# First layer's end of an eight-core macaron block: the last expert's output is added to the sum in PSUM by TensorE

**Trace summary.** How to read it: one execution, slowest core, us unless ns; L and a number is a source line. 1 busy time by engine, 2 the same in 40 slices (tenths; PEclk the granted TensorE clock), 3 DMA queues, 4 the chain that set the end, 5 groups by cost and what they waited for, 6 DMA issues and landing times.

```text
span 214.7 us, 3422 instructions; the slowest of 8 cores (211.0 to 214.7 us)
## 1 busy us (share of the span) xinstructions
PE 206.9 (96%) x1115; PEld 151.9 (71%) x1115; DVE 151.1 (70%) x408; ACT 142.5 (66%) x271; POOL 99.6 (46%) x130
## 2 busy tenths in 40 slices
PE   5999997999999999999999999999999999999994
PEld 1577885888888888467655545677788888888884
DVE  2778538676676897998999943649568676767681
ACT  2498674767776664599977685357767776766651
POOL 5107566975754934261234352200437755764420
PEclk9999999999999999999999999999999999999999
DMA  3994059928500000000000000530037800000001
GB/s 70 294 269 150 6 130 293 308 54 264 159 23 0 0 0 3 2 2 4 1 1 1 4 3 3 170 123 3 3 75 298 297 20 0 0 0 0 0 3 49
DMA packets 16497, 16.55 MB, mean 77 GB/s; under 512 B 2016, under 2 KB 10848, under 8 KB 16480
## 3 DMA queue, kind: packets, MB, share of 16 engines
q1 hardware_dynamic: 16192, 16.33, 25.5%
q10 hardware_dynamic: 288, 0.01, 0.1%
HBM read 16.01 MB, written 0.29 MB: 76 GB/s over the span
## 4 chain that ended last, share of the span: by engine, by line
PE 78%; DVE 9%; DMA 6%; ACT 3%; issue 1%; POOL 1%; SPq 0%; ACTq 0%
PE psum L1147 19%; PE psum L1148 18%; PE psum L1149 18%; PE psum L1364 5%; PE psum L1405 4%; PE psum L1334 3%; DMA shared<-cw_dram 3%; PE psum L1387 3%; DMA x_sb<-in_L_attn_x 2%; DMA cw_dram<-cw_rows 2%; PE psum L1285 2%; PE psum L1437 1%; DVE qt L879 1%; DVE junk L1074 1%; PE psum L1417 1%
## 5 line engine op out<-in xcount | busy, mean ns | idle before, releaser
L875 DVE TENSOR_TENSOR psum<-psum,shared 128x512 f32<-128x512 f32 x62 | 43.1, 698 | 32.3 <-ACT shared L629 32.2
L629 ACT ACTIVATE shared<-psum 128x512 f32<-128x512 f32 x62 | 37.0, 600 | 35.5 <-PE psum L1149 35.5
L1147 PE MATMUL psum<-xt_hi,w_hi 128*128 128x512 f32 x126 | 50.0, 397 | 0.0
L1148 PE MATMUL psum<-xt_lo,w_hi 128*128 128x512 f32 x126 | 49.7, 395 | 0.0
L1149 PE MATMUL psum<-xt_hi,w_lo 128*128 128x512 f32 x126 | 49.7, 394 | 0.0
L879 DVE TENSOR_TENSOR qt<-psum,qt 128x512 fp32r<-128x512 f32 x62 | 42.2, 681 | 0.2 <-ACT qt L636 0.2
L485 POOL TENSOR_TENSOR w_lo<-w_raw,w_hi 128x512 fp32r<-128x512 f32 x21 | 27.1, 1294 | 30.9 <-ACT w_hi L672 30.6
L636 ACT CAST qt<-psum 128x512 fp32r<-128x512 f32 x62 | 36.1, 582 | 2.3 <-DVE psum L875 2.2
L491 POOL TENSOR_TENSOR shared<-shared 128x512 f32<-128x512 f32 x14 | 18.1, 1292 | 25.6 <-DVE shared L915 25.5
L1147 PE MATMUL psum<-qt,w_hi 128*128 128x512 f32 (+1 forms) x72 | 27.5, 382 | 1.4 <-DVE qt L879 1.4
L1147 PEld LDWEIGHTS psum<-xt_hi,w_hi 128*128 128x128 f32 x126 | 23.8, 189 | 6.3 <-issue 0.4
(11 more groups left out here) (178 smaller groups left out, 293.6 us busy)
## 6 DMA issues: line engine op xcount, KB each, us to landing
shared<-cw_dram SPq DMA_DIRECT2D x16, 256.0 KB, 7.3
w_raw<-in_L_ffn_w_gate SPq DMA_DIRECT2D x8, 256.0 KB, 5.6
w_raw<-in_L_ffn_w_up SPq DMA_DIRECT2D x8, 256.0 KB, 5.5
w_raw<-in_L_ffn_w_down SPq DMA_DIRECT2D x8, 256.0 KB, 7.1
kcat<-in_L_ffn_w_gate SPq DMA_DIRECT2D x6, 256.0 KB, 5.9
kcat<-in_L_ffn_w_up SPq DMA_DIRECT2D x6, 256.0 KB, 6.0
kcat<-in_L_ffn_w_down SPq DMA_DIRECT2D x6, 256.0 KB, 7.8
x_sb<-in_L_attn_x SPq DMA_DIRECT2D x2, 128.0 KB, 3.3
```

Of the source, the lines that this page charges most:

```text
L629: nc.scalar.activation(s_buf[:, f % 2, :], gate(n, f), ACT.Silu).then_inc(silu_done, 1)
L875: nc.vector.tensor_tensor(up(n, f), up(n, f), s_buf[:, f % 2, :], ALU.mult).then_inc(h_done, 1)
L1147: nc.tensor.matmul(o, a_hi, b_hi, start=start, stop=False)
L1148: nc.tensor.matmul(o, a_hi, b_lo, start=False, stop=False)
```

**Timings so far.**

| what | value |
|---|---|
| median of 3 runs | 216.12 us (215.89 to 216.41) |
| the profiled execution | 216.78 us, span 214.7 us on the slowest core |
| cores' spans | 211.0 to 214.7 us |
| PE / DVE / ACT / POOL busy | 96% / 70% / 66% / 46% of the span |
| granted TensorE clock | 9 tenths or more in each of the 40 slices |
| chain that ended last | PE 78%, DVE 9%, DMA 6%, ACT 3%, issue 1%, POOL 1% |

**Computes.**

```python
def ffn(x, w_router, w_gating, w_gate, w_up, w_down):       # 8 experts, F = 512
    router_probs = softmax(x @ w_router)
    gate_weights = softmax((x @ w_gating) / 0.1)
    h = silu(x @ w_gate[e]) * (x @ w_up[e])                 # per expert e
    expert_out = h @ w_down[e]
    cw = router_probs * gate_weights
    cw = cw / (cw.sum(-1) + 1e-9)
    return sum(expert_out[e] * cw[:, e])

x = x + 0.5 * ffn(layernorm(x), ...)                        # first layer
x = x + attention(layernorm(x), Wqkv, W1p, W2p, ...)        # layernorm here: no gain, no bias
x = x + 0.5 * ffn(layernorm(x), ...)                        # second layer
```

**Change tried.** At the first layer's end the addition of the last `o_tmp` to `f_acc` on GpSimd, the semaphore `f_used` and the four transposes of the sum are gone. Instead each half of `f_acc`, and later each half of `o_tmp`, is multiplied with `ident` into the same PSUM region, accumulating, right beside the products with `centre`. The products of `f_acc` for the first half stand ahead of the last `down`, those for the second half behind it and ahead of the products of `o_tmp`. The target banks become 4 and 6 instead of 4 and 5, `keep_clock` writes bank 7 instead of 6, and VectorE takes the statistics of the first half before it splits the second half.

```diff
@@ -249,8 +248,7 @@
         LT = psum[:, 5, :]
         LG = psum[:, 6, 0:NT * NR]
         CT = psum[0:NE * NT, 5, 0:P]
-        FT = [[psum[:, 4 + t // 2, P * (t % 2):P * (t % 2 + 1)] for t in range(NT)],
-              [psum[:, 2 + half, 0:2 * P].rearrange("p (t d) -> p t d", t=2) for half in range(2)]]
+        FT = [[psum[:, b, 0:2 * P].rearrange("p (t d) -> p t d", t=2) for b in banks] for banks in ((4, 6), (2, 3))]
 
         PR = [psum[:, b, :].rearrange("p (t c) -> p t c", t=2) for b in range(NT)]
         S = [psum[:, 0:2, :], psum[:, 2:4, :]]
@@ -328,7 +326,7 @@
 
         def added(n):
 
-            return n + 1 + (n + 1) // NE if n >= 0 else 0
+            return n + 1 - (n + 1) // NE
 
         def group(ap, g):
 
@@ -538,11 +536,6 @@
             low_weights(1, 1)
             low_weights(1, 2)
             experts(0)
-            for half, cols in enumerate(HALVES):
-                pool.wait_ge(f_used, half + 1)
-                pool.wait_ge(o_read, weighed(NE - 1) - (1 - half))
-                nc.gpsimd.tensor_tensor(f_acc[:, cols], f_acc[:, cols], o_tmp[:, cols], ALU.add).then_inc(o_added, 1)
-
             pool.wait_ge(var_in, 1)
             nc.gpsimd.tensor_tensor(norm.rstd[:], norm.var[:], root_power[:], ALU.pow).then_inc(rooted, 1)
 
@@ -690,7 +683,7 @@
                 act.wait_ge(projected, b + 1)
                 nc.scalar.copy(point2[:, 2 * b:2 * b + 2, :], PR[b][:, :, D + 4 * H:]).then_inc(second_in, 1)
             act.wait_ge(stats_read, 1)
-            nc.scalar.copy(x_sb[:].rearrange("p (b t) d -> p b (t d)", b=2), psum[:, 4:6, 0:2 * P]).then_inc(x_copied, 1)
+            nc.scalar.copy(x_sb[:].rearrange("p (b t) d -> p b (t d)", b=2), psum[:, 4:7:2, 0:2 * P]).then_inc(x_copied, 1)
             for b in range(2):
                 tiles = slice(2 * H * b, 2 * H * (b + 1))
                 act.wait_ge(lines_raw, b + 1)
@@ -976,12 +969,12 @@
             def centred_stats(half):
                 dve.wait_ge(f_tr, half + 1)
                 for t in (2 * half, 2 * half + 1):
-                    last = nc.vector.bn_stats(norm.stats[:, t, :], FT[0][t])
+                    last = nc.vector.bn_stats(norm.stats[:, t, :], FT[0][half][:, t % 2, :])
                 return last
 
-            for half in range(2):
-                low_xt(1, half)
+            low_xt(1, 0)
             centred_stats(0)
+            low_xt(1, 1)
             centred_stats(1).then_inc(stats_read, 1)
             dve.wait_ge(stats_read, 1)
             for t in range(NT):
@@ -1249,32 +1242,37 @@
                 for f in range(FC - LAG, FC - 1):
                     down(end - 1, f)
                 pe.wait_ge(o_added, added(end - 2))
-                finish = finish_first if layer == 0 else finish_second
-                finish(0, f_acc)
+                centred = layer == 0
+                if centred:
+                    centre_half(0, f_acc)
+                turn_half(layer, 0, f_acc)
                 down(end - 1, FC - 1)
-                finish(1, f_acc)
+                if centred:
+                    centre_half(1, f_acc)
+                turn_half(layer, 1, f_acc)
                 for half in range(2):
                     pe.wait_ge(o_read, weighed(end - 1) - (1 - half))
-                    finish(half, o_tmp)
-                if layer == 0:
+                    if centred:
+                        centre_half(half, o_tmp)
+                    else:
+                        turn_half(layer, half, o_tmp)
+                if centred:
                     for half in range(2):
-                        pe.wait_ge(o_added, added(end - 1) - (1 - half))
-                        for t in (2 * half, 2 * half + 1):
-                            last = nc.tensor.transpose(FT[0][t], f_acc[:, P * t:P * (t + 1)], ident[:])
-                        last.then_inc(f_tr, 1)
-
-            def finish_first(half, term):
+                        turn_half(layer, half, o_tmp)
+
+            def centre_half(half, term):
 
                 first = term is f_acc
-                nc.tensor.matmul(XC[half], centre[:], term[:, HALVES[half]], start=first,
-                                 stop=not first).then_inc(f_used if first else xt_tr, 1)
-
-            def finish_second(half, term):
+                last = nc.tensor.matmul(XC[half], centre[:], term[:, HALVES[half]], start=first, stop=not first)
+                if not first:
+                    last.then_inc(xt_tr, 1)
+
+            def turn_half(layer, half, term):
 
                 first = term is f_acc
                 for i in range(2):
                     t = 2 * half + i
-                    last = nc.tensor.matmul(FT[1][half][:, i, :], term[:, P * t:P * (t + 1)], ident[:],
+                    last = nc.tensor.matmul(FT[layer][half][:, i, :], term[:, P * t:P * (t + 1)], ident[:],
                                             start=first and i == 0, stop=not first and i == 1)
                 if not first:
                     last.then_inc(f_tr, 1)
@@ -1311,7 +1309,7 @@
                     cols = slice(P * t, P * (t + 1))
                     last = product(PR[b][:, i, :], xt_hi[:, cols], xt_lo[:, cols], wa_hi[:, w], wa_lo[:, w], True, True)
                 last.then_inc(projected, 1)
-            keep_clock(20, 6)
+            keep_clock(20, 7)
 
             turns = 0
```

More of the change, by code:

```diff
@@ L194, in macaron_block @@
         o_added = sem("o_added")
-        f_used = sem("f_used")
         f_tr = sem("f_tr")
```

**Estimate beforehand.** The prediction took TensorE's unbroken issue at the first layer's end, which releases ScalarE and then VectorE, as the limit; two added groups of about 0.46 us gave 216.1 + 0.9 = 217.0 us, range 216.4 to 217.5 us.

**Effect.** The edit hardly moved the run time (+0.46%).

Before, the kernel took 216.0 us (median of 20 runs); with the change it takes 216.88 us (median of 20). The ratio is 1.0046, interval 1.0029 to 1.0063: slower, by 0.88 us at the medians. Ratios and intervals in this document compare undisturbed executions alone, so they need not be the quotient of two medians. The prediction was 217.0 us.

A forecast was written before the change was run, and what follows sets the result against it.

The forecast's parts named there:

- eight more fp32 pieces on TensorE ahead of the last output's centring product: First layer's end: two identity groups, about 0.46 us per half, make VectorE start about 0.9 us later.
- The price per piece: From twelve weight loads in 1.46 us at the second layer's end: about 0.12 us a piece, 0.46 us a half.
- issues without a pause: First layer's end: TensorE is the limit from the last expert's products through the centring products; no wait hides added pieces.
- the second group of pieces: Identity pieces, about 0.46 us, said to stand directly before the six pieces that release ScalarE.
- What was removed was off VectorE's path: GpSimd's addition and four transposes aren't on the path: statistics began at 83.47, once VectorE finished the low parts.
- The rear pieces: The output's identity products, behind the centring products, end about when VectorE has split the first half.
- The order of VectorE's work is changed but not its amount: First layer's end: VectorE does the same work in another order; no time was given for this.
- The output's own identity products push the projections by about 1.0 us, with room: Behind the centring products, they push the attention's projections by about 1.0 us, where VectorE has some room.
- The rest shifts as a whole: Attention and second layer are shifted as a whole: 216.1 + 0.9 = 217.0 us.
- The opposite case: GpSimd's half sums held projections and statistics; new pieces fill TensorE's wait: gain 0.4 us, 215.7 us; faster by over 0.2%: 0.07.

**Why the prediction was right.**

All times named "after the start" in this part are medians of the eight cores, counted from the first weight load of the first layer's centring product. A piece is one weight load with its pass through TensorE; an fp32 product is issued as two pieces.

**The main cause: eight more fp32 pieces on TensorE ahead of the last output's centring product, on the path that releases VectorE.** The prediction put them at 0.92 us (two halves of 0.46 us) and the loss at about 0.9 us; the kernel went from 216.0 to 216.88 us. The chain of waits of the changed kernel has the pieces at 0.45 us each half, 0.90 us together, and ScalarE starts the high part of the centred sum 0.85 us later (3.22 instead of 2.37 us after the start). Putting only eight such pieces, with a result that nobody reads, into the kernel before made it 1.0034 times as long (1.0018 to 1.0050) and moved the attention's first transpose by 0.84 us. Taking the eight pieces out of the changed kernel, with as many left behind the centring product (which leaves the last expert's output out of the sum), brought that transpose back to 0.04 us from before, with a total of 215.92 us, ratio 1.0008 (0.999 to 1.0026).

The price per piece was read somewhat loosely. Twelve weight loads in 1.46 us are 0.12 us each, and four of these 0.49 us, not the 0.46 us of the prediction; by its own row the sum would have been 0.97 us and 217.1 us. The 0.46 us is nearer to what was measured because the 1.46 us also contain the whole length of the last load.

**TensorE "issues without a pause" up to the centring products: nearly right, and the missing 0.05 us is the pause.** In the kernel before, the weight load for the output's first half waited 0.18 us for VectorE's weighing, the multiplication of the output with the token's weight:

```profile
80.99 0.78 DVE L915 TENSOR_TENSOR shared<-psum,shared 128x256 f32<-128x256 f32 x2 [0.68 <-PE psum L1149]
...
81.47 0.73 PEld L1269 LDWEIGHTS psum<-shared,centre 128*128 128x128 f32 x4 [0.18 <-DVE shared L915]
```

This cost the chain 0.07 us: its four centring pieces took 0.93 us before and 0.86 us after. In the changed kernel the weighing of that half ends 0.44 us before TensorE needs it, and the same weight load has no wait. The prediction also has the second group of pieces directly before the six centring pieces; it stands behind the first two of them. As ScalarE waits for pieces behind the group either way, the sum is the same.

**What was removed was off VectorE's path: right.** The prediction said that GpSimd's sum and the transposes don't set the end, as the statistics began when VectorE was through with its low parts. The timeline before shows that (L1263 are the transposes, two pieces for each half):

```profile
82.34 0.24 PEld L1263 LDWEIGHTS psum<-ident,shared 128*128 128x128 f32 x2
...
82.61 0.86 DVE L840 TENSOR_TENSOR xt_lo<-psum,xt_hi 128x256 fp32r<-128x256 f32 x2 [0.84 <-ACT xt_hi L606]
83.02 0.20 PEld L1263 LDWEIGHTS psum<-ident,shared 128*128 128x128 f32 x2 [0.44 <-POOL shared L544]
...
83.39 0.88 DVE L979 BATCH_NORM_STATS2 norm_stats<-psum 128x6 f32<-128x128 f32 x4
```

The last line has no wait, though TensorE itself waited 0.44 us for GpSimd before the second half's transposes. (The chain of waits has the statistics at 83.47 us, where the low parts end; in the timeline they begin at 83.39, overlapping that end.) GpSimd's page line fell from 99.6 to 98.3 us busy, and the time didn't.

**The rear pieces (those behind the centring product) end about when VectorE has split the first half: nearly right, and not free.** VectorE's first low part ends at 81.82 us and the pieces that its first statistics need end at 81.85 us; the statistics begin at 81.87. Without the rear pieces they would have begun earlier, overlapping the low part: leaving the rear pieces out brought the guard, the instruction behind the variance, from 5.97 to 5.83 us after the start, so they cost 0.14 us.

**The order of VectorE's work is changed but not its amount: right on the amount, but the order gave something.** The prediction gave the new order no gain of its own. With the front pieces in both kernels, the old order with GpSimd's sum and transposes reached the guard at 5.93 us and the new order without rear pieces at 5.83 us: 0.10 us less. The traces put nearly all of it on the order. In the old order the second low part begins 0.43 us after the first, 0.03 us after ScalarE has ended the second half's high part; an instruction that need not wait follows a low part after 0.34 us. In the new order the first half's statistics fill that time, and the second low part waits for nothing. The parts then add up at the guard: 0.85 (front) - 0.10 + 0.14 (rear) = 0.89 us, as measured. The two small terms that the forecast left out nearly cancel, and that they do is luck.

**The output's own identity products push the projections by about 1.0 us, with room: the push is right, its source is not.** The projections came 0.88 us later (4.26 instead of 3.38 us after the start), but the front pieces alone had moved them to 4.19 us. The output's own pieces add only 0.07 us: when they were left out of the changed kernel, TensorE idled 0.95 us ahead of the projections instead, by the code waiting for VectorE's first low part. VectorE didn't wait for the projections: its step from the guard to the first transpose took 6.02 us before (11.10 - 5.08) and 6.01 us after (11.98 - 5.97). So the wrong source changed nothing in the sum.

**The rest shifts as a whole: right.** The 0.88 us stand unchanged at the second layer's router and, in the medians, at its last identity products; no later wait took any of it up.

**The opposite case** (the wait for GpSimd's halves held the stage, and the new pieces fill a wait of TensorE for the weighing, a gain of 0.4 us) did not occur. Without the wait for GpSimd and without the front pieces the first transpose came no earlier than before, 11.14 against 11.10 us, and the wait that the pieces could fill was the 0.05 us above.

The page "Perfetto Trace Analysis" of the Trainium skill, section "Transposes", advises to do logical transposes as transposes and not as standard matmuls. This case's trace agrees: four transposes were four pieces before, and the products with the identity that take their place are sixteen, since each fp32 product is issued as two and each tile is done for two terms. Sixteen such pieces took 1.78 us in the chain of waits of the kernel in which all of them stood behind the centring product. The sixteen do an addition as well, which GpSimd did before.

**What to carry to other kernels.**

Before an addition moves from a side engine to TensorE, ask which of the two the next stage waits for: here GpSimd had time, and TensorE was the engine that released the whole stage. Count the added pieces that stand ahead of the releasing product and price each from the same form elsewhere in the trace; what stands behind it costs only what the next consumer can't hide (here 0.14 us for eight pieces). Where a short effect must be read, measure from a local event on all cores: the stage's start scattered by 3.7 us between the cores before and by 2.3 us after, the steps of the next 60 us by a few hundredths.

**What was not expected of the hardware.**

Two instructions of VectorE in a row overlap when the second doesn't wait: the statistics began 0.35 us after a low part of 0.42 us had begun. In the changed kernel the identity pieces ended at 81.85 us, 0.03 us after the low part, and the statistics began 0.47 us after it had begun. The chain of waits shows this wait as 0.02 us, as it counts from the end of the pieces, but against the overlapped start it costs about 0.12 us.

In the second layer some cores of an execution fall about 0.4 us behind the others, with a granted clock of 1.00 on all: one of eight before, two with the change, five with the front pieces alone. No experiment here looked for the cause.
